# Second layer: epsilon and power of both norms in one GpSimd pair per round

## The edit

Variance plus epsilon moves from VectorE to GpSimd, and the two norms of one round (the first of batch n, the second of batch n-3) share one tile: one addition and one power of GpSimd serve both. The two aggregations of a round stand together as the last step of VectorE's round, behind `biased`. The first norm's statistics move up to second place, behind `attended`. The statistics tiles and the reciprocals `rden` get two buffers, and waits follow them. The names of the semaphores are cut accordingly and left out below.

```diff
         x2 = [sb(f"x2{n}", [P, TT, D]) for n in range(4)]
         xr = [sb(f"xr{n}", [P, TT, D]) for n in range(2)]
         side = [sb(f"side{n}", [P, TT, J]) for n in range(4)]
-        neghalf = sb("neghalf", [P, TT])
+        neghalf, eps = sb("neghalf", [P, 2, TT]), sb("eps", [P, 2, TT])
         _, coef, bias_w = small
         sided = [sb(f"sided{n}", [P, TT, J]) for n in range(2)]
-        bn = [sb(f"bn{n}", [P, TT, 6]) for n in range(2)]
-        turnstile = [sb(f"turnstile{n}", [P, 1]) for n in range(2)]
-        mv = [sb(f"mv{n}", [P, TT, 2]) for n in range(2)]
-        var = [sb(f"var{n}", [P, 4, TT]) for n in range(2)]
-        rstd = [sb(f"rstd{n}", [P, 4, TT]) for n in range(2)]
+        bn = [[sb(f"bn{n}{m}", [P, TT, 6]) for m in range(2)] for n in range(2)]
+        turnstile = sb("turnstile", [P, 1])
+        mv = [sb(f"mv{n}", [P, 2, TT, 2]) for n in range(2)]
+        var = sb("var", [P, 2, TT])
+        rstd = [sb(f"rstd{n}", [P, 2, TT]) for n in range(4)]
         xt = [sb(f"xt{n}", [P, KD, S]) for n in range(2)]
         att = [sb(f"att{n}", [P, TT, J]) for n in range(2)]
         negmax = sb("negmax", [P, TT])
         den = sb("den", [P, TT])
-        rden = sb("rden", [P, TT])
+        rden = [sb(f"rden{n}", [P, TT]) for n in range(2)]
         pt = sb("pt", [J, S])
         x3 = [sb(f"x3{n}", [P, TT, D]) for n in range(4)]
         pre = [sb(f"pre{n}", [P, TT, D]) for n in range(2)]
...
         side_in = [sem(f"side_in{n}") for n in range(4)]
         sided_a, sided_b = sem("sided_a"), sem("sided_b")
         bn_done = [sem("bn0"), sem("bn1")]
-        mv_done = [sem("mv0"), sem("mv1")]
-        var_done = [sem("var0"), sem("var1")]
-        half_set = sem("half_set")
-        rstd_done = [sem("rstd0"), sem("rstd1")]
+        mv_done, var_done, half_set, rstd_done = sem("mv"), sem("var"), sem("half_set"), sem("rstd")
         xt_made = [sem("xt_made0"), sem("xt_made1")]
         xt_out = [sem("xt_out0"), sem("xt_out1")]
         sim_made, att_done, max_done, exped, inverted = sem("sim_made"), sem("att_done"), sem("max_done"), sem("exped"), sem("inverted")
...
 
         @block.gpsimd
         def _(pool):
-            pool.memset(neghalf[:, :], -0.5).then_inc(half_set, 1)
-            pool.wait_ge(half_set, 1)
-
-            def rsqrt(which, b):
-
-                pool.wait_ge(var_done[which], b.n + 1)
-                nc.gpsimd.tensor_tensor(rstd[which][:, b.c % 4, :], var[which][:, b.c % 4, :], neghalf[:, :], ALU.pow).then_inc(rstd_done[which], 1)
+            pool.memset(neghalf[:, :, :], -0.5).then_inc(half_set, 1)
+            pool.memset(eps[:, :, :], EPS).then_inc(half_set, 1)
+            pool.wait_ge(half_set, 2)
+
+            def rsqrt(n):
+
+                rows = slice(int(not n.real()), 1 + int(n.shift(-3).real()))
+                pool.wait_ge(mv_done, n.n + 1)
+                nc.gpsimd.tensor_tensor(var[:, rows, :], mv[n.c % 2][:, rows, :, 1], eps[:, rows, :], ALU.add).then_inc(var_done, 1)
+                pool.wait_ge(var_done, n.n + 1)
+                nc.gpsimd.tensor_tensor(rstd[n.c % 4][:, rows, :], var[:, rows, :], neghalf[:, rows, :], ALU.pow).then_inc(rstd_done, 1)
 
             def add_keys(b):
 
...
             def body(n):
                 if n.shift(-5).real():
                     finish(n.shift(-5))
-                if n.shift(-3).real():
-                    rsqrt(1, n.shift(-3))
                 if n.real():
                     add_keys(n)
-                    rsqrt(0, n)
+                if n.real() or n.shift(-3).real():
+                    rsqrt(n)
 
             loop(pool, body, LAGS)
 
...
         def _(dve):
             V = nc.vector
             def statistics(which, b, src):
+                turn = b.shift((0, 3)[which])
+                if turn.at_least(2):
+                    dve.wait_ge(mv_done, turn.n - 1)
                 for t in range(TT):
-                    last = V.bn_stats(bn[which][:, t, :], src[:, t, :])
+                    last = V.bn_stats(bn[which][turn.c % 2][:, t, :], src[:, t, :])
                 last.then_inc(bn_done[which], 1)
 
-            def aggregate(which, b):
-                dve.wait_ge(bn_done[which], b.n + 1)
-                V.memset(turnstile[which][:, :], 0.0)
-                for t in range(TT):
-                    last = V.bn_aggr(mv[which][:, t, :], bn[which][:, t, :])
-                last.then_inc(mv_done[which], 1)
-
-            def add_eps(which, b):
-                dve.wait_ge(mv_done[which], b.n + 1)
-                V.tensor_scalar(var[which][:, b.c % 4, :], mv[which][:, :, 1], EPS, None, ALU.add).then_inc(var_done[which], 1)
+            def aggregate(n):
+
+                b3 = n.shift(-3)
+                if n.real():
+                    dve.wait_ge(bn_done[0], n.n + 1)
+                if b3.real():
+                    dve.wait_ge(bn_done[1], b3.n + 1)
+                if n.at_least(2):
+                    dve.wait_ge(rstd_done, n.n - 1)
+                V.memset(turnstile[:, :], 0.0)
+                for which in range(int(not n.real()), 1 + int(b3.real())):
+                    for t in range(TT):
+                        last = V.bn_aggr(mv[n.c % 2][:, which, t, :], bn[which][n.c % 2][:, t, :])
+                last.then_inc(mv_done, 1)
 
             def add_side(b):
                 dve.wait_ge(sim_made, b.n + 1)
                 dve.wait_ge(sided_b, b.n + 1)
-                dve.wait_ge(rstd_done[0], b.n + 1)
+                dve.wait_ge(rstd_done, b.n + 1)
                 if b.at_least(2):
                     dve.wait_ge(pt_made, b.n - 1)
                 for t in range(TT):
                     last = V.scalar_tensor_tensor(out=att[b.c % 2][:, t, :], in0=sim_ps[:, t * J:(t + 1) * J],
-                                                  scalar=rstd[0][:, b.c % 4, t:t + 1], in1=sided[b.c % 2][:, t, :],
+                                                  scalar=rstd[b.c % 4][:, 0, t:t + 1], in1=sided[b.c % 2][:, t, :],
                                                   op0=ALU.mult, op1=ALU.add)
                 last.then_inc(att_done, 1)
                 dve.wait_ge(att_done, b.n + 1)
...
 
             def invert(b):
                 dve.wait_ge(exped, b.n + 1)
-                if b.at_least(1):
-                    dve.wait_ge(x3_done, b.n)
-                V.reciprocal(rden[:, :], den[:, :]).then_inc(inverted, 1)
+                if b.at_least(2):
+                    dve.wait_ge(x3_done, b.n - 1)
+                V.reciprocal(rden[b.c % 2][:, :], den[:, :]).then_inc(inverted, 1)
 
             def attended(b):
                 dve.wait_ge(inverted, b.n + 1)
...
                 if b.at_least(4):
                     dve.wait_ge(res_done, b.n - 3)
                 for t in range(TT):
-                    last = V.scalar_tensor_tensor(out=x3[b.c % 4][:, t, :], in0=pv_ps[:, t * D:(t + 1) * D], scalar=rden[:, t:t + 1],
+                    last = V.scalar_tensor_tensor(out=x3[b.c % 4][:, t, :], in0=pv_ps[:, t * D:(t + 1) * D], scalar=rden[b.c % 2][:, t:t + 1],
                                                   in1=xr[b.c % 2][:, t, :], op0=ALU.mult, op1=ALU.add)
                 last.then_inc(x3_done, 1)
 
             def biased(b):
                 dve.wait_ge(ff_made, b.n + 1)
-                dve.wait_ge(rstd_done[1], b.n + 1)
+                dve.wait_ge(rstd_done, b.n + 4)
                 if b.at_least(2):
                     dve.wait_ge(res_done, b.n - 1)
                 for t in range(TT):
                     last = V.scalar_tensor_tensor(out=pre[b.c % 2][:, t, :], in0=ff_ps[:, t * D:(t + 1) * D],
-                                                  scalar=rstd[1][:, b.c % 4, t:t + 1], in1=bias_w[:, :],
+                                                  scalar=rstd[(b.c + 3) % 4][:, 1, t:t + 1], in1=bias_w[:, :],
                                                   op0=ALU.mult, op1=ALU.add)
                 last.then_inc(pre_done, 1)
 
...
                 b1, b2, b3, b4 = n.shift(-1), n.shift(-2), n.shift(-3), n.shift(-4)
                 if b3.real():
                     attended(b3)
+                if n.real():
+                    dve.wait_ge(x_in[n.c % 4], 16 * (n.turn(4) + 1))
+                    statistics(0, n, x2[n.c % 4])
                 if b2.real():
                     invert(b2)
                 if b3.real():
...
                     statistics(1, b3, x3[b3.c % 4])
                 if b1.real():
                     add_side(b1)
-                if b3.real():
-                    aggregate(1, b3)
-                if n.real():
-                    dve.wait_ge(x_in[n.c % 4], 16 * (n.turn(4) + 1))
-                    statistics(0, n, x2[n.c % 4])
-                if b3.real():
-                    add_eps(1, b3)
-                if n.real():
-                    aggregate(0, n)
-                    add_eps(0, n)
                 if b4.real():
                     biased(b4)
+                if n.real() or b3.real():
+                    aggregate(n)
 
```

(4 more changed lines are left out.)

## The computation

```python
def _layernorm(x, axis=-1, eps=1e-05):
    m = jnp.mean(x, axis=axis, keepdims=True)
    v = jnp.var(x, axis=axis, keepdims=True)
    return (x - m) / jnp.sqrt(v + eps)
...
    # second layer, attention
    Q = q_in @ Wq.T + bq
    K = k_in @ Wk.T + bk
    V = v_in @ Wv.T + bv
    att = jnp.einsum('bsd,btd->bst', Q, K) * scale
    att = att + beta_risk * phi_risk + beta_prio * phi_prio - beta_impl * phi_impl
    w = jax.nn.softmax(att, axis=-1)
    return jnp.einsum('bst,btd->bsd', w, V)
...
    # second layer, feed-forward
    h = x @ weight @ aux_weight1 @ aux_weight2
    return jnp.tanh(h + bias)
...
    x = x + _L1_xattn_ref(_layernorm(x), ctx, ctx, fside, fside, fside, ...)
    x = x + _L1_ffn_ref(_layernorm(x), ...)
```

## The kernel as it stood

| | before |
|---|---|
| median of 3 runs | 886.51 us (884.43 to 887.35) |
| profiled execution, its own time | 884.79 us |
| span of the profiled execution | 883.0 us |
| second layer, first load to the end | 789.2 to 883.0 us |
| busy TensorE / VectorE / ScalarE / GpSimd, 840 to 860 us | 19.86 / 19.23 / 12.52 / 13.95 us of 20 |
| granted TensorE clock, 820 to 860 us | 1.00 |

### Its profile

One profiled execution on the slowest core, in us unless ns is written; L12 is line 12 of the kernel. 1 busy time (PEld: TensorE's weight loads), 2 busy tenths in 40 slices (PEclk: granted clock), 3 DMA queues, 4 the chain that ended last, 5 costly groups with the idle time before them and its releaser, 6 DMA issues. The chain is left out here.

```text
span 883.0 us, 18112 instructions
## 1 busy us (share of the span) xinstructions
PE 800.7 (91%) x6111; PEld 696.7 (79%) x6112; DVE 620.6 (70%) x1513; ACT 461.4 (52%) x1001; POOL 447.8 (51%) x475
## 2 busy tenths in 40 slices
PE   6899999999999999999999876867889999829996
PEld 5678888888888889888888665767678888728885
DVE  4677777776776776777766735864588899507996
ACT  4465565556556565655655433630355555315663
POOL 0355555555555654645555522522137776534665
PEclk9999999999999999999999976985799999968999
DMA  6401012102101110120110006300424555435652
GB/s 219 131 2 62 20 53 71 49 14 71 59 24 46 59 59 12 59 71 24 36 36 24 16 22 212 111 12 25 148 98 122 135 156 112 49 73 169 187 163 96
DMA packets 51932, 68.57 MB, mean 78 GB/s; under 512 B 8751, under 2 KB 46119, under 8 KB 50727
## 3 DMA queue, kind: packets, MB, share of 16 engines
q1 hardware_dynamic: 45735, 59.51, 21.0%
q0 software_dynamic: 6144, 8.39, 5.4%
HBM read 51.11 MB, written 16.78 MB: 77 GB/s over the span
## 5 line engine op out<-in xcount | busy, mean ns | idle before, releaser
L599 POOL TENSOR_TENSOR a_prob<-a_prob,a_negmax 128x480 f32<-128x480 f32 x128 | 123.6, 986 | 212.0 <-DVE a_negmax L755 212.0
L544 ACT ACTIVATE a_prob<-a_prob,a_rstd_b 128x240 f32<-128x240 f32 x256 | 112.9, 490 | 79.2 <-POOL a_prob L599 77.6
L607 POOL TENSOR_TENSOR a_prob<-a_prob,a_rden 128x480 f32<-128x480 f32 x128 | 126.7, 1011 | 2.2 <-DVE a_rden L765 2.2
L632 DVE TENSOR_TENSOR a_otl<-ap_pv,a_oth 128x512 fp32r<-128x512 f32 x64 | 44.2, 691 | 101.5 <-ACT a_oth L535 101.5
L746 DVE TENSOR_TENSOR a_prob<-ap_sim,a_bias 128x480 f32<-128x480 f32 x128 | 77.6, 648 | 6.6 <-PE ap_sim L415 6.6
L415 PEld LDWEIGHTS ap_sim<-a_kt,a_qt 64*128 64x128 f32 x1024 | 62.1, 187 | 24.2 <-issue 23.1
L330 PE MATMUL ap_job<-a_xth,a_wqhi 128*128 128x256 f32 x256 | 77.8, 304 | 2.6 <-ACT a_v L505 1.8
L428 PE MATMUL ap_t<-ident,a_prob 128*120 128x128 f32 x512 | 71.5, 283 | 7.4 <-POOL a_prob L607 7.4
L755 DVE TENSOR_REDUCE a_negmax<-a_prob 128x4 f32<-128x480 f32 x128 | 76.9, 642 | 0.0
L330 PE MATMUL ap_job<-a_wohi,a_oth 128*128 128x256 f32 x256 | 73.1, 285 | 3.4 <-DVE a_otl L632 3.2
L527 ACT COPY a_pt<-ap_t 120x512 f32<-120x512 f32 x128 | 69.7, 596 | 8.8 <-PE ap_t L428 8.8
(11 more groups left out here) (288 smaller groups left out, 2246.8 us busy)
## 6 DMA issues: line engine op xcount, KB each, us to landing
expert_raw<-in_we SPq DMA_DIRECT2D x8, 1536.0 KB, 7.5
a_xt<-in_xt SPq DMA_DIRECT2D x16, 256.0 KB, 3.3
a_xin<-in_x SPq DMA_DIRECT2D x16, 256.0 KB, 4.1
a_xres<-in_x SPq DMA_DIRECT2D x16, 256.0 KB, 2.8
x<-a_x SPq DMA_DIRECT2D x16, 256.0 KB, 3.9
xn<-a_xn SPq DMA_DIRECT2D x16, 256.0 KB, 2.2
l_x<-x SPq DMA_DIRECT2D x16, 256.0 KB, 3.0
l_xr<-x SPq DMA_DIRECT2D x16, 256.0 KB, 2.7
```

What stands on the lines that cost most here:

```text
L544: last = nc.scalar.activation(ap, ap, ACT.Exp, scale=rstd_x[b.par][:, t:t + 1])
L599: nc.gpsimd.tensor_tensor(ap, ap, negmax[g % 2][:, odd, :].unsqueeze(2).to_broadcast([P, TT * 2, J]), ALU.add).then_inc(shifted, 1)
L607: nc.gpsimd.tensor_tensor(ap, ap, rden[g % 2][:, odd, :].unsqueeze(2).to_broadcast([P, TT * 2, J]), ALU.mult).then_inc(normed, 1)
```

## Timing with the edit

The kernel needs nearly the same time, 0.39% less.

The changed kernel took 882.72 us (median of 20 runs, 879.03 to 885.30), beside 886.34 us (20 runs) of the kernel before on the same chip: a ratio of 0.9961, 95% interval 0.9951 to 0.9971, or 2.6 to 4.3 us saved.

The account below looks back on a forecast made before the run. The prediction took VectorE to hold TensorE back slightly in the second layer, with TensorE then setting the pace. From 886.5 us it took 2.0 us for full rounds and 0.2 us for draining ones: 884.3 us, range 881.8 to 887.0.

Parts of the forecast that it names:

- the structure: Second layer, steady part: TensorE stands right behind VectorE, so only about 0.15 us a round returns before TensorE sets the pace.
- 6 to 7: Second layer: 16 batches would give back 6 to 7 us if VectorE alone set the pace.
- the sum: Whole second layer: 2.0 us from full rounds plus 0.2 us from draining rounds, 2.2 us off 886.5 us.
- within 0.3%: Total time: a change of at most 0.3% either way, given a chance of 0.49.
- GpSimd's pair costs no new wait: GpSimd, second layer: one addition and one power over four numbers end before the next score addition, even at twice a power's price.
- The way to a slower end: Second layer: exponentials some 0.6 us later; if ScalarE's copy delays the feed 0.2 us in 13 rounds, 889 us; slower, chance 0.09.
- 0.15 us times about 13 full rounds, 2.0 us: Second layer's full rounds: VectorE delays TensorE's feed matmuls by about 0.15 us a round, 2.0 us to come back.
- 0.2 us for the draining rounds: Second layer's last rounds, while the pipeline drains: a further gain of 0.2 us added to the full rounds' gain.
- about 0.4 us of every batch: VectorE, second layer: saving from two epsilon additions of 176 ns each, one memset and two waits, about 0.4 us a batch.

## Review

### Why the prediction was right, and where its terms were off

The main cause: before, VectorE's round of 4.74 us, or longer (4.78 us on the average of the eleven full rounds, two of which took about 5.0), set the pace of the second layer, and TensorE waited for it at the feed matmuls. The change takes both epsilon additions, a memset and the waits beside them out of VectorE's round and shortens it to about 4.15 us, so TensorE sets the pace, at its own 4.57 us a full round. Shown by leaving half of the scores, 0.44 us of TensorE's work in a round, out of either kernel: the full rounds of the kernel before did not move (52.63 against 52.62 us), those of the changed kernel fell from 50.30 to 46.13 us.

Right was the structure: that TensorE stands right behind VectorE and takes most of the saving, so that some 2 us and not 6 to 7 come back from the full rounds. The time, 882.72 us, lies in the range of 881.8 to 887.0, 1.6 us below the 884.3 that I named; but it lies there by the width of the range, for the layer gave back 4.21 us where the sum had 2.2. The outcome that I had called the likeliest, within 0.3%, is not the measured one, 0.39% faster (interval 0.29 to 0.49). The Trainium skill says that matmul busy time is not a good measure of how near TensorE is to its peak (Perfetto Trace Analysis, section "Identifying the Most-Contended Engine"). The trace agrees in so far as TensorE read 39.63 busy of 40 us while VectorE held it back.

Right was that GpSimd's pair costs no new wait: an addition of 0.20 and a power of 1.02 us end 0.88 us before the factor is used (behind four steps of VectorE; the prediction counted three). The way to a slower end that the prediction named did half come: with the first norm's statistics ahead of the score addition, the exponentials start 3.21 us after `attended` in a full round, 2.75 us before, so 0.46 us later (0.6 was feared). But the copy behind them on ScalarE still came in time: no feed of a full round waited for it; one wait of 0.7 us, at the last batch, is all that the profile lists.

Off was the term "0.15 us times about 13 full rounds, 2.0 us". There were 11 full rounds, and each gave 0.21 us on the average, 2.32 us in all; too many rounds and too little of each made up for one another, which is luck. I had read the wait from one ordinary round. It missed that the feed itself ran 0.07 us sooner once it was not held (1.73 against 1.80 us to the next transposes), and that two of the eleven distances between feeds were 5.07 and 4.98 us instead of 4.6 to 4.8.

The step that failed most was "0.2 us for the draining rounds": they gave 2.00 us. After the last load the transposes, and a round later the scores, fall away from TensorE, but VectorE keeps most of its steps. So the room between the engines, 0.2 us in a full round, is wider there: without the transposes TensorE needs 4.13 us in the changed kernel, and without the scores 3.26 us. The profile of before had held a sign of it: the feed's 1.6 us of waits for VectorE were three waits, 0.23 us in a full round and 0.37 and 0.97 us in draining ones. The four distances between feeds were 4.74, 4.26, 3.13 and 3.38 us. Timeline of TensorE in the kernel before:

```profile
859.97 1.97 PE L1911 MATMUL lp_ff<-second_ffn,l_xt 128*128 128x256 f32 x8
...
864.71 1.97 PE L1911 MATMUL lp_ff<-second_ffn,l_xt 128*128 128x256 f32 x8 [0.37 <-DVE l_pre L2072]
...
868.97 1.99 PE L1911 MATMUL lp_ff<-second_ffn,l_xt 128*128 128x256 f32 x8
...
872.10 1.97 PE L1911 MATMUL lp_ff<-second_ffn,l_xt 128*128 128x256 f32 x8
...
875.48 1.97 PE L1911 MATMUL lp_ff<-second_ffn,l_xt 128*128 128x256 f32 x8 [0.97 <-DVE l_pre L2072]
```

and in the kernel after, where they are 4.13, 3.26, 3.05 and 3.07 us:

```profile
858.75 1.89 PE L1908 MATMUL lp_ff<-second_ffn,l_xt 128*128 128x256 f32 x8
...
862.88 1.89 PE L1908 MATMUL lp_ff<-second_ffn,l_xt 128*128 128x256 f32 x8
...
866.14 1.91 PE L1908 MATMUL lp_ff<-second_ffn,l_xt 128*128 128x256 f32 x8
...
869.19 1.97 PE L1908 MATMUL lp_ff<-second_ffn,l_xt 128*128 128x256 f32 x8
...
872.26 1.99 PE L1908 MATMUL lp_ff<-second_ffn,l_xt 128*128 128x256 f32 x8 [0.68 <-ACT l_xt L1941]
```

The first two, 0.61 and 1.00 us shorter, make four fifths of that gain. In the second, TensorE had waited 0.53 us before for the exponentials. With the epsilon additions alone moved, the draining rounds took 14.01 us, and with order, merging and buffers alone 14.18 us, against 15.51 before and 13.51 after both: where TensorE leaves room, more of VectorE's saving counts.

Also off was VectorE's own saving, "about 0.4 us of every batch": it was about 0.59 us (4.74 to 4.15 us). That did not matter for the full rounds, where 0.17 us of VectorE's work (4.74 to 4.57) was enough in an ordinary round. It is also why neither half of the change is the cause by itself: with the epsilon alone moved to GpSimd the kernel took 881.09 us (ratio 0.9951, interval 0.9931 to 0.9972), with the order, the merging and the buffers alone 884.21 us (0.9966, 0.9943 to 0.9988), and both had full rounds of 4.57 us. Their times can't be ranked by these intervals; by the traces, the layer took 86.68, 87.40 and, with both, 86.74 us. By the traces, that second half saves VectorE an addition of 0.17 us, a memset of 0.06 us and a wait of 0.10 us ahead of the reciprocal, about 0.3 us, which is as much as the 0.26 us (4.74 to 4.48 us) by which its round fell. No run took these parts, or the sequence of the steps, by itself.

### What to carry to other kernels

When two engines are both nearly full, find the one that paces by looking at who is held, and by how much: the gain from relieving it ends where the other engine's own round begins, and a second relief of the same engine then adds nothing in the full rounds. Work out the filling and draining rounds by themselves: the engines lose different steps there, so a gain that is capped in the steady part can come through nearly in full: here the draining rounds gave 0.50 us each and the full ones 0.21, of some 0.6 us that VectorE saved; the filling gave nothing. A round length read from a trace where another engine paces is only an upper bound of the engine's own.

### What the runs showed of the hardware

GpSimd's power on 128 partitions takes 0.70 us over two numbers each and 1.02 us over four, so merging two of them saved 0.38 us; an addition over the same four numbers took 0.20 us.

Six profiled executions, which have the same code ahead of the second layer, began it between 790.82 and 795.30 us. This scatter of 4.5 us is larger than the effect that was studied, while the 11 full rounds took 50.29 to 50.30 us in the three kernels that TensorE paced with its whole work. For a change in a late stage, the length of the stage in the trace told the kernels apart more sharply than the total times.
